# Linear attention in the token stage: values folded into the output weights

## What was changed

Keys are multiplied with the normed rows directly (two products of 512 columns per image and layer), then scaled by the norm's gain. The values weights are transposed and multiplied with the output weights once per layer, in new steps V0 and V1; W multiplies with that. The norm's bias passes through the folded weights into the output bias (VS on VectorE, V2). The addition of the output bias on GpSimd moves from T to W.

```diff
+FOLD = [(("A", 0, 0), "V0", 1), (("A", 0, 0), "V0", 0), (("A", 0, 1), "V1", 0), (("B", 0, 0), "VS", 0),
+        (("A", 0, 2), "V2", 0), (("T", 0, 3), "V1", 1), (("B", 0, 1), "VS", 1), (("A", 0, 3), "V2", 1)]
...
+    for behind, stage, l in FOLD:
+        order.insert([job[:3] for job in order].index(behind) + 1, (stage, l, None, ()))
...
 # TensorE
                     for t in mine:
-                        o = act_job()
-                        nc.tensor.matmul(o, yT[:, t * P:(t + 1) * P], qkvw_sb[:, l, 2 * INNER:3 * INNER],
-                                         start=True, stop=True).then_inc(act_ready, 1)
                         o = acc_job()
                         nc.tensor.matmul(o, yT[:, t * P:(t + 1) * P], qkvw_sb[:, l, 0:INNER], ...
+                if stage == "V0":
+                    o = act_job()
+                    for c in range(NPAIR):
+                        last = nc.tensor.transpose(o[:, c * P:(c + 1) * P],
+                                                   qkvw_sb[:, l, 2 * INNER + c * P:2 * INNER + (c + 1) * P], ident[:])
+                if stage == "V1":
+                    pe.wait_ge(outw_in, 16)
+                    pe.wait_ge(act_taken, fold_job[l])
+                    halves_ = [act_job() for _ in range(2)]
+                    for c in range(NPAIR):
+                        for i, half in enumerate((0, HD)):
+                            last = nc.tensor.matmul(halves_[i][:, c * P:(c + 1) * P], wv_T[half:half + HD, l, c, :],
+                                                    outw_sb[half:half + HD, l, c, :], start=True, stop=True,
+                                                    tile_position=(half, 0))
+                if stage == "V2":
+                    pe.wait_ge(fold_ready, l + 1)
+                    nc.tensor.matmul(acc_job()[:, 0:D], beta_all[l], fold_sum[l], start=True, stop=True).then_inc(acc_ready, 1)
...
                 if stage == "W":
-                        last = nc.tensor.matmul(bank(7)[:, h * P:(h + 1) * P], ctx_bd[:, b, h, :], outw_sb[:, l, h, :],
-                                                start=True, stop=True)
+                        for i, half in enumerate((0, HD)):
+                            last = nc.tensor.matmul(bank(7)[half:half + HD, h * P:(h + 1) * P],
+                                                    yk[:, b, h * P + half:h * P + half + HD], w_vo[l][:, i, h, :],
+                                                    start=True, stop=True, tile_position=(0, half))
...
                 if stage == "K":
-                    for h in range(NPAIR):
-                        for s in range(2):
-                            for half in (0, HD):
-                                one = slice(h * P + half, h * P + half + HD)
-                                last = nc.tensor.matmul(o[half:half + HD, one], v_tok[2 * b + s][:, one],
-                                                        k_tok[:, 2 * b + s, one], start=(s == 0), stop=(s == 1),
-                                                        tile_position=(0, half))
+                    for s in range(2):
+                        last = nc.tensor.matmul(o, x_nrm[:, 2 * b + s, :], k_tok[:, 2 * b + s, :], start=(s == 0), stop=(s == 1))
...
 # ScalarE
                 if stage == "A":
                     for hp in range(2):
-                        src = act_job()
-                        nc.scalar.activation(v_tok[2 * b + hp], src, ACT.Identity).then_inc(act_taken, 1)
+                if stage == "V0":
+                    src = act_job().rearrange("p (c d) -> p c d", c=NPAIR)
+                    nc.scalar.activation(wv_T[:, l, :, :], src, ACT.Identity).then_inc(act_taken, 1)
+                if stage == "V1":
+                    for i in range(2):
+                        src = act_job().rearrange("p (c d) -> p c d", c=NPAIR)
+                        nc.scalar.activation(w_vo[l][:, i, :, :], src, ACT.Identity).then_inc(act_taken, 1)
...
 # VectorE
+                if stage == "VS":
+                    dve.wait_ge(cols_in, 16)
+                    dve.wait_ge(act_taken, folded[l])
+                    nc.vector.reduce_sum(fold_sum[l], image_sb[l][:, 1, :].rearrange("p (h d) -> p d h", h=2 * NPAIR), AX.X)
+                    nc.vector.tensor_scalar(beta_all[l], ones[:], cols_sb[:, 2 + l:3 + l], None,
+                                            ALU.mult).then_inc(fold_ready, 1)
+                if stage == "V2":
+                    src = acc_job()[:, 0:D]
+                    out_bias = rows_sb[:, (1 + l) * D:(2 + l) * D]
+                    nc.vector.scalar_tensor_tensor(out_bias, src, HD ** -0.5, out_bias, ALU.mult, ALU.add).then_inc(acc_taken, 1)
...
                 if stage == "K":
-                    src = acc_job().rearrange("p (h n) -> p h n", h=NPAIR)
-                    nc.vector.tensor_copy(ctx_bd[0:HD, b, :, 0:HD], src[0:HD, :, 0:HD])
-                    nc.vector.tensor_copy(ctx_bd[HD:P, b, :, HD:P], src[HD:P, :, HD:P]).then_inc(acc_taken, 1)
+                    nc.vector.tensor_scalar(yk[:, b, :], acc_job(), cols_sb[:, l:l + 1], None, ALU.mult).then_inc(acc_taken, 1)
...
 # GpSimd
-            nc.gpsimd.memset(mid[:, 2048:4096], 0.0).then_inc(consts_ready, 1)
```

More of the change, by code:

```diff
@@ L89, in schedule @@
     order[begin:] = [named[name] for name in CLOSE]
+    for behind, stage, l in FOLD:
+        order.insert([job[:3] for job in order].index(behind) + 1, (stage, l, None, ()))
     return order
 NORMS = ("conv", "C", "D2", "H", "N")
-ACC_JOBS = {"conv": 2, "A": 2, "B": 1, "K": 1, "C": 2, "D2": 2, "H": 2}
-ACT_JOBS = {"T": 1, "A": 2, "B": 1, "D1": 2, "PT": 1, "PP": 2, "PV": 1}
+ACC_JOBS = {"conv": 2, "A": 2, "B": 1, "K": 1, "V2": 1, "C": 2, "D2": 2, "H": 2}
+ACT_JOBS = {"T": 1, "V0": 1, "V1": 2, "B": 1, "D1": 2, "PT": 1, "PP": 2, "PV": 1}
 TOK_ACC, TOK_ACT = [sum(_jobs.get(_s, 0) for _s, *_ in schedule()) for _jobs in (ACC_JOBS, ACT_JOBS)]
@@ L131, in fusion_kernel @@
         k_tok = carve(NT_IMG * INNER).rearrange("p (t n) -> p t n", t=NT_IMG)
-        mlp_hid = carve(4 * NT_IMG * P).rearrange("p (h n) -> p h n", h=4)
+        hid_flat = carve(4 * NT_IMG * P)
+        mlp_hid = hid_flat.rearrange("p (h n) -> p h n", h=4)
+        wv_T = hid_flat[:, 0:LAYERS * INNER].rearrange("p (l c d) -> p l c d", l=LAYERS, c=NPAIR)
+        fold_sum, beta_all = [[hid_flat[:, LAYERS * INNER + (2 * i + l) * D:LAYERS * INNER + (2 * i + l + 1) * D]
+                               for l in range(LAYERS)] for i in range(2)]
         yT = carve(NT_IMG * P)
         image_sb = [big[:, b * KT * NPIX:(b + 1) * KT * NPIX].rearrange("p (i n) -> p i n", i=4) for b in range(NB)]
-        q_tok, v_tok = [[image_sb[t // 2][:, i, (t % 2) * INNER:(t % 2 + 1) * INNER] for t in range(NT_IMG)]
-                        for i in range(2)]
+        q_tok = [image_sb[t // 2][:, 0, (t % 2) * INNER:(t % 2 + 1) * INNER] for t in range(NT_IMG)]
+        w_vo = [image_sb[l][:, 1, :].rearrange("p (i c d) -> p i c d", i=2, c=NPAIR) for l in range(LAYERS)]
         kT, qT = [[image_sb[b][:, i, :].rearrange("p (h n) -> p h n", h=NPAIR) for b in range(NB)] for i in (2, 3)]
@@ L179, in fusion_kernel @@
         x_nrm = mid[:, 1024:2048].rearrange("p (t d) -> p t d", t=NT_IMG)
-        ctx_bd = mid[:, 2048:4096].rearrange("p (b k d) -> p b k d", b=NB, k=NPAIR)
+        yk = mid[:, 2048:4096].rearrange("p (b n) -> p b n", b=NB)
         ctx_w = mid[:, 4096:6144].rearrange("p (b k d) -> p b k d", b=NB, k=NPAIR)
@@ L272, in fusion_kernel @@
         patch_in = [None, None] + [sem(f"patch_in{b}") for b in range(2, NB)]
-        rows_in, tokw_in = sem("rows_in"), sem("tokw_in")
+        rows_in, tokw_in, outw_in = sem("rows_in"), sem("tokw_in"), sem("outw_in")
         small_in, cols_in, qkvw_in, headb_in = sem("small_in"), sem("cols_in"), sem("qkvw_in"), sem("headb_in")
         xbias_ready = sem("xbias_ready")
+        fold_ready = sem("fold_ready")
         consts_ready = sem("consts_ready")
@@ L323, in fusion_kernel @@
         out_init, plan_consts = sem("out_init"), sem("plan_consts")
-        NCONST = 17
+        NCONST = 16
         def head_base(n):
@@ L388, in _ @@
             for dst, src, s in ((cols_sb[:], cols, cols_in), (qkvw_sb, qkv_w, qkvw_in),
-                                (patch_sb[2], patches[2], patch_in[2]), (outw_sb, out_w, tokw_in),
+                                (patch_sb[2], patches[2], patch_in[2]), (outw_sb, out_w, outw_in),
                                 (patch_sb[3], patches[3], patch_in[3]), (ff1w_sb, ff1_w, tokw_in),
@@ L542, in _ @@
                                zero_rows[k * CB:(k + 1) * CB, 0:C]).then_inc(rows_out[k], 16)
-            t_norm, before_attention = {}, [True] * NB
+            t_norm, before_attention, folds = {}, [True] * NB, {}
             pool.wait_ge(rows_in, 16)
@@ L579, in _ @@
                     norm_root(1)
+                if stage == "V2":
+                    folds[l] = jobs
+                attends = stage == "T" and l < LAYERS and before_attention[b]
```

(51 more changed lines are left out.)

## What the kernel has to compute

```python
for i in range(2):
    y = _ln(x, ln1_g[i], ln1_b[i])
    q, k, v = jnp.split(y @ qkv_w[i], 3, axis=-1)
    ...
    q = jax.nn.softmax(q, axis=-1) * scale
    k = jax.nn.softmax(k, axis=-2)
    ctx = jnp.einsum('bhnd,bhne->bhde', k, v)
    att = jnp.einsum('bhnd,bhde->bhne', q, ctx)
    att = att.transpose(0, 2, 1, 3).reshape(b, n, INNER)
    x = x + att @ out_w[i] + out_b[i]
    y = _ln(x, ln2_g[i], ln2_b[i])
    x = x + jax.nn.gelu(y @ ff1_w[i] + ff1_b[i]) @ ff2_w[i] + ff2_b[i]
```

## The kernel as it stood

| what | value |
|---|---|
| median of 3 runs | 667.53 us (666.59 to 668.0) |
| the profiled execution | 664.99 us, span 663.2 us |
| granted TensorE clock, mean | 0.977 |
| busy PE / DVE / ACT / POOL | 610.5 / 397.1 / 386.3 / 280.7 us |
| share of the chain that ended last | PE 65%, ACT 10%, DVE 10%, issue 6%, POOL 4%, DMA 2% |

### Its profile

How to read it: one execution, slowest core, us unless ns; L and a number is a source line. 1 busy time by engine, 2 the same in 40 slices (tenths; PEclk the granted TensorE clock), 3 DMA queues, 4 the chain that set the end, 5 groups by cost and what they waited for, 6 DMA issues and landing times.

```text
span 663.2 us, 17432 instructions
## 1 busy us (share of the span) xinstructions
PE 610.5 (92%) x5097; PEld 424.2 (64%) x5098; DVE 397.1 (60%) x1428; ACT 386.3 (58%) x744; POOL 280.7 (42%) x328
## 2 busy tenths in 40 slices
PE   5989999998988999999999999899999999999970
PEld 5778786787662222222222235699999999999960
DVE  0447867885575056666666655656666666666650
ACT  0234538633448999999999997334444444444430
POOL 3222233333252236556666446513545453444451
PEclk9999999999999999999999999789999999999995
DMA  8999999910033665555554416598999999899935
GB/s 311 424 300 329 328 337 334 337 42 1 25 84 79 183 183 160 154 158 156 155 159 143 74 36 214 169 315 235 242 235 250 243 243 248 226 243 244 241 37 83
DMA packets 75555, 132.00 MB, mean 199 GB/s; under 512 B 34219, under 2 KB 60252, under 8 KB 74236
## 3 DMA queue, kind: packets, MB, share of 16 engines
q1 hardware_dynamic: 60156, 114.56, 55.2%
q0 software_dynamic: 11712, 14.19, 11.4%
q10 hardware_dynamic: 3648, 2.75, 1.3%
HBM read 105.53 MB, written 58.42 MB: 247 GB/s over the span
## 4 chain that ended last, share of the span: by engine, by line
PE 65%; ACT 10%; DVE 10%; issue 6%; POOL 4%; DMA 2%; DVEq 0%; ACTq 0%; POOLq 0%; SPq 0%
PE ps L1092 13%; PE ps L1121 9%; PE ps L1102 7%; PE ps L954 7%; ACT mid L1284 6%; PE ps L941 5%; ACT big L1284 3%; PE ps L756 3%; PE ps L765 2%; PE ps L786 2%; PE ps L796 2%; PE ps L793 2%; PE ps L880 1%; PE ps L862 1%; POOL rstd L552 1%
## 5 line engine op out<-in xcount | busy, mean ns | idle before, releaser
L1284 ACT ACTIVATE mid<-ps 128x1536 f32<-128x1536 f32 x108 | 153.6, 1473 | 5.6 <-PE ps L941 4.8
L1092 PE MATMUL ps<-big 128*128 128x128 f32 x756 | 98.8, 281 | 0.3 <-ACT big L1310 0.3
L696 POOL DMA_INDIRECT out<-big,mid x34 | 53.2, 1565 | 100.7 <-ACT mid L1329 75.3
L1092 PEld LDWEIGHTS ps<-big 128*128 128x128 f32 x756 | 91.8, 193 | 4.2 <-ACT big L1310 0.5
L941 PE MATMUL ps<-mid 52*128 52x512 f16 x432 | 85.3, 383 | 6.5 <-ACT mid L1284 2.1
L1320 ACT ACTIVATE big<-big 128x384 f32<-128x384 f32 x63 | 33.0, 524 | 93.0 <-DVE big L1736 89.1
L954 PE MATMUL ps<-mid 128*32 128x384 f32 x864 | 84.6, 494 | 0.9 <-issue 0.9
L1736 DVE TENSOR_SCALAR big<-ps,big 128x128 f32<-128x128 f32 x183 | 53.0, 346 | 39.3 <-issue 35.1
L1121 PE MATMUL ps<-big 128*128 x378 | 68.5, 331 | 2.0 <-issue 1.5
L1121 PEld LDWEIGHTS ps<-big 128*128 128x128 f32 x378 | 61.5, 193 | 3.0 <-issue 2.9
L941 PEld LDWEIGHTS ps<-mid 52*128 52x128 f16 x432 | 16.2, 94 | 67.1 <-ACT mid L1284 45.3
(11 more groups left out here) (285 smaller groups left out, 1071.4 us busy)
## 6 DMA issues: line engine op xcount, KB each, us to landing
big<-w_cat SPq DMA_DIRECT2D x63, 576.0 KB, 4.5
expert_in<-expert_in SPq DMA_DIRECT2D x16, 1774.5 KB, 45.7
big<-expert_in SPq DMA_DIRECT2D x63, 136.5 KB, 3.6
w_cat<-w_a SPq DMA_DIRECT2D x4, 1536.0 KB, 7.1
big<-w SPq DMA_DIRECT2D x2, 2304.0 KB, 8.5
big<-patches SPq DMA_DIRECT2D x8, 512.0 KB, 9.0
big<-patches SPq DMA_DIRECT2D x2, 2048.0 KB, 21.6
w_cat<-w_b SPq DMA_DIRECT2D x2, 1536.0 KB, 7.1
```

The costliest lines, as they stand in the source:

```text
L696: nc.gpsimd.indirect_dma_start(sums[r], bass.IndirectOffsetOnAxis(ap=tok_idx[q], axis=0), yt[q], None, compute_op=ALU.add).then_inc(y_out[ ...
L1092: last = nc.tensor.matmul(banks[half][:, c * P:(c + 1) * P], w1_t[q][:, half * FF + c * P:half * FF + (c + 1) * P], xtT[r][:, 0:P], start= ...
L1284: nc.scalar.activation(probs[kb % 4], SETS[kb % 2], ACT.Exp, scale=0.5).then_inc(probs_ready, 1)
```

## Timing with the edit

The kernel now needs 3.7% more time.

The changed kernel takes 692.68 us (median; 691.99 to 693.89) against 667.76 us for the kernel before: a ratio of 1.0373, with a 95% interval of 1.0339 to 1.0408. The forecast was 664.7 us, in 661.5 to 668.0 us. The profiled execution took 691.99 us, with a span of 690.2 us and a mean granted TensorE clock of 0.960 (0.977 before).

The account below looks back on a forecast made before the run. It took TensorE and VectorE as nearly full together in the token stage. Of 5.9 us net off TensorE, layer 0 would gain nothing or half a microsecond, layer 1 about 2.5 us: 664.7 us, between 661.5 and 668.0 us.

Parts of the forecast that it names:

- the fold was priced by its durations: Fold steps, both in layer 0: +3.3 us on TensorE for both layers, 1.8 us per layer on VectorE, 3.6 us in all.
- the saving of the first images: Layer 0: TensorE's saving at the first images is eaten by the folds, so the layer gains nothing or half a microsecond.
- The worst case given: Folds delay layer 0's VectorE chain by 3.6 us, half-array products don't pair, layer 1 keeps only 1.5 us: about 669.6 us.
- layer 1 was to keep 2.5 us of TensorE's saving: Layer 1, without fold work, keeps about 2.5 us of its 4.6 us saving, the rest hidden behind VectorE.
- the two full stretches: Two 20 us token-stage stretches, image keys and queries overlapping: TensorE busy 19.20 and 19.65 us, VectorE 18.30 and 18.86 us.
- W's half-array products pair: Product with the folded weights: W stays near its 0.89 us if its half-array products pair.
- VectorE's one scaling: K's two copies of 0.43 us on VectorE become one operation, which saves little.
- K's two products: TensorE: K goes from 1.15 us to two products of 512 columns, 1.72 us, eight times, so +4.6 us.

## Review

### Why the prediction was wrong

**The main cause: where the fold's steps stand in the in-order lists.** The fold is the work that multiplies the values weights with the output weights ahead of time: V0 and V1 on TensorE and ScalarE, VS on VectorE, V2 on TensorE and VectorE, each once per layer. The change was forecast to gain 3 us and lost 25 us. With the same work and only the fold's eight steps at other places in the list the kernel took 671.27 us against 668.21 us before. So about 21 of the 25 us, 692.68 to 671.27 us, came from the places and not from the work. With no fold at all it took 669.9 us, which the noise does not part from 671.27 us. In the profile of the change, TensorE stood still five times in layer 0 at the fold's steps (2.57, 5.18, 4.07, 1.25 and 3.54 us, 16.6 in all; the kernel before had one long wait in the same stretch, 1.86 us). The first two waits come of a chain over three engines: the next image's transposes need a PSUM bank that a fold step filled; ScalarE empties that bank only after the exponentials of the queries, which stand ahead in its list; those wait for VectorE's subtraction of the query maxima. The second V1 waited its 1.25 us in the same way, for a bank that a transpose had filled. The first V1's products were done at 47.6 us and their copies began at 52.05 us. V2 waited for the same subtraction directly (4.07 and 3.54 us), because the bank that it takes still held queries, and VS's 2.1 us stood ahead of that subtraction on VectorE. The Trainium skill, "TensorE: Matmul & The Clock Gate", section "Architectural detail: the array is 16× 32×32, not 1× 128×128", calls ScalarE and VectorE "strict FIFO". The trace agrees: for 4.5 us V1's finished products stood in their bank behind ScalarE's earlier instructions.

**The lower clock added to the damage.** Around and behind the longest wait the granted clock was 0.61 (50 to 55 us, the end of the wait and the start of the convolution) and 0.70 (55 to 60 us, all convolution), a mixture of the levels of 1.2 and 2.4 GHz. The convolutions of the third and fourth image took 8.90 and 9.57 us in place of 7.3 us, K (keys times normed rows) up to 2.93 us in place of 1.95 us. The excess of the six slowed steps (both convolutions, the second V1, two Ks and a W, the product with the folded weights) adds up to 7.4 us. With products of no use put into the waits, both convolutions took 7.31 us and the kernel 685.31 us, ratio 1.0275 where the change had 1.0373. The Trainium skill, "TensorE: Matmul & The Clock Gate", section "What's actually happening", says that "the default state is throttled, and activity releases the throttle". This run agrees, since the convolutions' own work was the same and only the standstill ahead of them was gone. By the profile, waits (16.6 - 1.9 = 14.7 us) and slow clock (7.4 us) make 22.1 of layer 0's 22.5 us; the work taken away and added there about cancels.

**The step that failed first: the fold was priced by its durations.** The prediction summed what the fold adds, 3.3 us on TensorE and 1.8 us per layer on VectorE, and let it eat the saving of the first images, so that layer 0 would gain nothing or half a microsecond. It lost 22.5 us. The durations were sized too low, but by little: on TensorE, at full clock, 1.04 us for both V0, 1.16 for each V1 and 0.39 for each V2, 4.1 us in all, and on VectorE 1.90 + 0.28 + 0.28 = 2.5 us per layer (the reduction over 1,024 elements took 1.90 us where 1.3 us was forecast). What was missing is whom each step makes wait, and for what. The worst case given, 669.6 us, let VectorE be late by the fold's own 3.6 us only, and so missed this too. Both halves of the fold count: with only the transposes and weight products (V0, V1) at better places the kernel took 683.66 us (one execution). Of layer 0's loss some 9 us went with them, and some 12 us more with V2 and VS; V2 and VS were not parted.

**The second step that failed: layer 1 was to keep 2.5 us of TensorE's saving.** It has no fold, and it took 74.6 us against 73.8 us. TensorE's busy time there fell by 3.3 us, but its waits for the subtraction of the query maxima rose from 0.3 to 5.3 us. With the fold left out altogether the kernel took 669.9 us, ratio 1.0022 (0.9993 to 1.0051): no gain. The prediction had taken both engines for nearly full, with TensorE waiting for VectorE in the two full stretches, and still gave half of the saving to the end. In the kernel before, TensorE waited for VectorE only 0.7 and 0.2 us in these stretches; without the values products and the fold it was 2.3 us in each. The values products had filled the time in which VectorE works through the key maxima and the query maxima and subtraction of one image. Without them, and without the fold, TensorE waits for that subtraction, 11.9 us in all against 2.2 us before. Taking the query maxima off VectorE gained about 5.8 us in the kernel without the fold and 3.1 us in the kernel before. So VectorE's chain is on the path in both; that it weighs more without the values products is shown by the profiled layers (8.0 against 2.3 us shorter), not by the times, whose intervals overlap. One of the new waits without the fold, 3.58 us, even brought the lower clock: the convolution behind it took 9.01 us in place of 7.38 us.

**What held.** W's half-array products pair, 1.02 us against 0.89 us before. VectorE's one scaling of 0.74 us in place of two copies of 0.43 us saves little, as was said. K's two products, forecast at 1.72 us, take 1.92 us in the chain at full clock, a small miss of 1.6 us over eight times.

### What to carry to other kernels

A step put into an in-order list can cost far more than its duration, by what it makes its neighbours wait: for each new step on a rotating buffer, follow who empties that buffer and what stands ahead on that engine. Here moving eight steps was worth 21 us, with the same work. When two engines are both near full, as here, work taken from one may buy nothing until the other's chain is shorter, and the idle time that it leaves may lower TensorE's clock for what follows.

### What was not expected of the hardware

Behind waits of 2.6 to 5.2 us TensorE's granted clock was lower, down to 0.61 in a stretch of 5 us. K (keys times normed rows) at a granted clock of 0.50, the level of 1.2 GHz, took 3.75 us where it takes 1.95 us at full clock. Even a wait of 3.58 us that came in place of useful work (the kernel without the fold) made the next convolution take 9.01 us in place of 7.38 us. The length of a wait alone did not decide it: behind a wait of 2.86 us, in the kernel without the fold and the query maxima, the clock stayed at 1.00 and the convolution took 7.38 us.

A reduction over 1,024 elements read with a stride, into 128 sums, took 1.90 us, where one over 512 elements in rows, into 8 sums, took 0.66 us: nearly three times as long for twice the elements. No run parts the stride from the number of sums.
